# Expert blocks with the activation ahead of the next weights' split, longer weight runs and smaller scatters

**Trace summary.** The page is one execution under the profiler, slowest core; times in us unless marked ns, Lnnn a source line. Parts: engine busy times, 40 slices in busy tenths (PEclk is TensorE's granted clock), DMA queues, the critical chain, the costliest instruction groups (busy, mean ns, idle before and its releaser), DMA issues.

```text
span 445.6 us, 7911 instructions
## 1 busy us (share of the span) xinstructions
PE 370.9 (83%) x1837; PEld 291.4 (65%) x1837; DVE 365.4 (82%) x790; ACT 278.7 (63%) x452; POOL 185.0 (42%) x306
## 2 busy tenths in 40 slices
PE   4899889999999998672599999999999999898000
PEld 4687768887777786451477777777777777666000
DVE  3999888999999987787599989998999999886032
ACT  3635446565655654354489988888888899875000
POOL 5312334544445433424826544545554465223200
PEclk9999999999999999885699999999999999999755
DMA  8993876565212110111399999999999999983598
GB/s 274 335 233 98 315 226 206 173 185 170 82 63 72 49 49 33 42 61 40 86 301 322 377 373 339 325 358 343 351 366 379 357 331 362 359 253 50 98 422 342
DMA packets 50009, 102.48 MB, mean 230 GB/s; under 512 B 6731, under 2 KB 7371, under 8 KB 49968
## 3 DMA queue, kind: packets, MB, share of 16 engines
q1 hardware_dynamic: 42496, 90.68, 58.0%
q0 software_dynamic: 6752, 11.15, 12.0%
q10 hardware_dynamic: 720, 0.21, 0.2%
HBM read 88.40 MB, written 19.32 MB: 242 GB/s over the span
## 4 chain that ended last, share of the span: by engine, by line
PE 29%; DVE 11%; issue 6%; DMA 5%; ACT 4%; SPq 1%; ACTq 1%; POOLq 0%; DVEq 0%
PE bank L1724 17%; PE bank L1748 8%; DMA ring<-odd_sums 3%; ACT w_hi L887 3%; PE bank L1708 2%; PE bank L1733 2%; DVE m_all L1434 2%; DVE w_lo L1439 1%; DVE xn L1428 1%; DMA sums<-xt,row_idx 1%; ACT late L899 1%; DVE w_lo L1434 1%; DMA small<-token_rows,slot_row 1%; SPq L500 1%; DVE xnT_lo L1449 1%
## 5 line engine op out<-in xcount | busy, mean ns | idle before, releaser
L1434 DVE TENSOR_TENSOR w_lo<-ring,w_hi 128x1024 fp32r<-128x1024 f32 x38 | 46.3, 1218 | 2.8 <-DMA small<-token_rows,slot_row 2.8
L1439 DVE TENSOR_TENSOR w_lo<-ring,w_hi 128x1024 fp32r<-128x1024 f32 x37 | 45.0, 1216 | 0.0
L1434 DVE TENSOR_TENSOR m_all<-ring,m_all 128x1024 fp32r<-128x1024 f32 x36 | 43.8, 1217 | 0.7 <-ACT m_all L881 0.7
L1724 PE MATMUL bank<-m_all,late 128*128 128x512 f32 x144 | 41.1, 407 | 1.2 <-issue 1.2
L887 ACT CAST w_hi<-ring 128x1024 fp32r<-128x1024 f32 x37 | 38.5, 1040 | 0.0
L881 ACT CAST w_hi<-ring 128x1024 fp32r<-128x1024 f32 x38 | 38.1, 1057 | 0.0
L881 ACT CAST m_all<-ring 128x1024 fp32r<-128x1024 f32 x36 | 36.1, 1057 | 1.4 <-DMA ring<-in_L_ffn_w_gate_up_dram 1.2
L629 POOL DMA_INDIRECT small<-token_rows,slot_row x24 | 29.3, 1222 | 10.7 <-issue 10.7
L1560 PE MATMUL bank<-m_all,late 128*128 128x512 f32 x96 | 27.2, 428 | 5.7 <-ACT late L724 5.7
L1724 PEld LDWEIGHTS bank<-m_all,late 128*128 128x128 f32 x144 | 25.7, 188 | 7.2 <-issue 1.6
L1449 DVE TENSOR_TENSOR xnT_lo<-bank,late 128x256 fp32r<-128x256 f32 x37 | 15.7, 424 | 16.1 <-ACT late L899 15.7
(11 more groups left out here) (268 smaller groups left out, 1042.7 us busy)
## 6 DMA issues: line engine op xcount, KB each, us to landing
ring<-in_L_ffn_w_gate_up_dram SPq DMA_DIRECT2D x37, 1024.0 KB, 9.4
ring<-in_L_ffn_w_down_dram SPq DMA_DIRECT2D x37, 512.0 KB, 11.0
xt<-in_x_dram SPq DMA_DIRECT2D x53, 64.0 KB
sums<-h SPq DMA_DIRECT2D x12, 256.0 KB, 2.2
odd_sums<-h SPq DMA_DIRECT2D x12, 256.0 KB, 3.3
token_rows<-xf SPq DMA_DIRECT2D x11, 272.0 KB, 2.3
ring<-sums SPq DMA_DIRECT2D x4, 736.0 KB, 8.1
ring<-odd_sums SPq DMA_DIRECT2D x4, 736.0 KB, 9.4
```

The costliest lines, as they stand in the source:

```text
L1434: dve.tensor_tensor(wgu_lo[u][:, half, :], wgu[w][:, half, :], wgu_hi[u][:, half, :], ALU.subtract).then_inc(wgu_lo_ready, 1)
L1439: dve.tensor_tensor(wdn_lo[u], wdn[w], wdn_hi[u], ALU.subtract).then_inc(wdn_lo_ready, 1)
L1724: last = pe.matmul(p_gu[u][:, :], (xeT_lo if part == 1 else xeT)[u][:, k, :], (wgu_lo if part == 2 else wgu_hi)[u][:, k, :], start=(part = ...
```

**Old kernel.**

| | before |
|---|---|
| time, median of 3 runs | 449.5 us |
| profiled execution | 447.65 us |
| its span | 445.6 us |
| TensorE matmuls, busy | 370.9 us (83%) |
| VectorE busy | 365.4 us (82%) |
| ScalarE busy | 278.7 us (63%) |
| GpSimd busy | 185.0 us (42%) |
| 90 to 190 us (tiles): TensorE, VectorE, ScalarE busy | 91.27, 88.61, 53.98 us |
| 300 to 350 us (experts): TensorE, VectorE, ScalarE busy | 49.26, 45.55, 44.21 us |
| splitting of weights on ScalarE (1,024 columns) | 1,040 to 1,057 ns each, 3 in a block |
| low parts of weights on VectorE (1,024 columns) | 1,216 to 1,218 ns each, 3 in a block |

**Task.**

```python
# h: (1472, 512)
h = layer_norm(layer_norm(x, g1, b1) @ W + b, g2, b2)
h = h + attn(layernorm(h))           # a linear mix, then a residual and an rmsnorm
xf = layernorm(h)
scores = softmax(xf @ w_cls.T)       # 64 columns; the first 32 are real experts
topk_idx = top_k(scores + bias, 8)
w = chosen scores / their sum * 1.5
# each real expert e, for the tokens that chose it (256 at most):
gu = buf[e] @ w_gate_up[e]           # (rows, 512) @ (512, 512)
g, u = split(gu, 2)
y = (silu(g) * u) @ w_down[e]        # (rows, 256) @ (256, 512)
out[token] += w[token, e] * (1 + w_zero[token]) * y
h = h + out
```

**Change tried.** In the expert blocks ScalarE now does the silu of block e between the two halves of the gate-and-up split of block e+1, and the down split of block e moves from the end of the step before to just behind the copy of the transposed activation. VectorE multiplies silu by up ahead of all the low parts of e+1. Weights are laid out so that a partition holds four (two for down) neighbouring rows, 8 KB and 4 KB in one run in place of 2 KB; the transposes take every fourth (second) column to match. A scatter now has 32, 64 or 128 rows by the expert's count, in place of 64 or 128. In the tiles, ScalarE copies the transposed xn ahead of normalising x.

```diff
-                sp.dma_start(wgu[r], w_gate_up[bass.ds(e, 1)].rearrange("o (k p) n -> p (o k) n", p=P))\
+                sp.dma_start(wgu[r], w_gate_up[bass.ds(e, 1)].rearrange("o (p k) n -> p (o k) n", p=P))\
-                sp.dma_start(wdn[r], w_down[bass.ds(e, 1)].rearrange("o (k p) n -> p (o k) n", p=P))\
+                sp.dma_start(wdn[r], w_down[bass.ds(e, 1)].rearrange("o (p k) n -> p (o k) n", p=P))\
...
-                above = pool.value_load(many[0:1, e:e + 1], min_val=0, max_val=1)
+                above = pool.value_load(many[0:1, e:e + 1], min_val=0, max_val=2)
                 with pool.If(above > 0):
-                    add_rows(Step(0, e, RING), slots_of(e), P)
+                    with pool.If(above > 1):
+                        add_rows(Step(0, e, RING), slots_of(e), P)
+                    with pool.If(above < 2):
+                        add_rows(Step(0, e, RING), slots_of(e), FEW[1])
                 with pool.If(above < 1):
-                    add_rows(Step(0, e, RING), slots_of(e), FEW)
+                    add_rows(Step(0, e, RING), slots_of(e), FEW[0])
...
                 else:
+                    copy_T(s + -1, xn_transposed, p_xnT, xnT, attn_done, xnT_copied)
                     norm_x(s + 2)
-                    copy_T(s + -1, xn_transposed, p_xnT, xnT, attn_done, xnT_copied)
                     copy_xT(s + 1)
...
             def expert_step(e):
                 if not isinstance(e.i, int) or e.off > 0:
                     copy_actT(e + -1)
-                if_real(act_e, count, e + 1, split_gate_up)
+                    split_down(e)
+                if_real(act_e, count, e + 1, lambda b_: split_gate_up(b_, 0))
                 silu_gate(e)
-                if_real(act_e, count, e + 1, copy_xeT)
+                if_real(act_e, count, e + 1, lambda b_: (copy_xeT(b_), split_gate_up(b_, 1)))
                 if not isinstance(e.i, int) or e.off > 0:
                     weigh(e + -1, (e + -1).n)
-                if_real(act_e, count, e + 1, split_down)
...
                 low_down(e)
-                if_real(dve, count, e + 1, lambda b_: low_gate_up(b_, 0))
                 gate_times_up(e)
-                if_real(dve, count, e + 1, lambda b_: (low_xeT(b_), low_gate_up(b_, 1)))
+                if_real(dve, count, e + 1, lambda b_: (low_gate_up(b_, 0), low_xeT(b_), low_gate_up(b_, 1)))
...
-                    last = pe.transpose(p_xeT[u][:, k * P:(k + 1) * P], xe[r][:, k * P:(k + 1) * P], ident[:, :])
+                    last = pe.transpose(p_xeT[u][:, k * P:(k + 1) * P], xe[r][:, k:D:KD], ident[:, :])
...
-                    last = pe.transpose(p_actT[u][:, k * P:(k + 1) * P], act[u][:, k * P:(k + 1) * P], ident[:, :])
+                    last = pe.transpose(p_actT[u][:, k * P:(k + 1) * P], act[u][:, k:I:KI], ident[:, :])
```

More of the change, by code:

```diff
@@ L91, in audio_tower @@
     HALVES = CAP // P
-    FEW = P // 2
+    FEW = (P // 4, P // 2)
     LO = 16
@@ L224, in audio_tower @@
         slot_row = sb("slot_row", [P, E * HALVES], U32)
-        many = sb("many", [1, E], I32)
+        many, some = sb("many", [1, E], I32), sb("some", [1, E])
         over, over_at = sb("over", [E, 1], BF16), sb("over_at", [E, E], BF16)
@@ L873, in _, with split_gate_up @@
             tile_steps(act_e, step)
[L875 to L881, removed]
+            def split_gate_up(b_, k):
+                u, w, half = b_.slot(2), b_.slot(WRING), slice(k * KD // 2, (k + 1) * KD // 2)
+                if k == 0:
+                    act_e.wait_ge(wgu_loaded[w], b_.turn(WRING) * 16 + 16)
+                    wait(act_e, gu_done, b_.n - 1)
+                act_e.copy(wgu_hi[u][:, half, :], wgu[w][:, half, :]).then_inc(wgu_hi_ready, 1)
             def split_down(b_):
@@ L916, in _ @@
             act_e.wait_ge(attn_done, TILES)
-            split_gate_up(Step(0, 0, RING))
+            split_gate_up(Step(0, 0, RING), 0)
+            split_gate_up(Step(0, 0, RING), 1)
             split_down(Step(0, 0, RING))
@@ L937, in over_block @@
                 copy_actT(b_ + -1)
+                with act_e.If(j.n < count):
+                    split_down(b_)
                 with act_e.If((j + 1).n < count):
-                    split_gate_up(b_ + 1)
+                    split_gate_up(b_ + 1, 0)
                 with act_e.If(j.n < count):
@@ L943, in over_block @@
                     copy_xeT(b_ + 1)
+                    split_gate_up(b_ + 1, 1)
                 weigh(b_ + -1, over_expert(act_e, j + -1))
-                with act_e.If((j + 1).n < count):
-                    split_down(b_ + 1)
                 stand(act_e)
@@ L1421, in _ @@
             links.chain(dve.tensor_scalar(over[:, :], p_attn[0:E, 2 * E:2 * E + 1], float(P), None, ALU.is_gt))
-            dve.tensor_scalar(many[:, :], p_attn[0:1, 0:E], float(FEW), None, ALU.is_gt).then_inc(over_ready, 1)
+            links.chain(dve.tensor_scalar(some[:, :], p_attn[0:1, 0:E], float(FEW[0]), None, ALU.is_gt))
+            dve.scalar_tensor_tensor(many[:, :], p_attn[0:1, 0:E], float(FEW[1]), some[:, :], ALU.is_gt, ALU.add).then_inc(over_ready, 1)
             def gate_times_up(b_):
@@ L1484, in over_block @@
                     low_down(b_)
+                    gate_times_up(b_)
                 with dve.If((j + 1).n < count):
                     low_gate_up(b_ + 1, 0)
-                with dve.If(j.n < count):
-                    gate_times_up(b_)
-                with dve.If((j + 1).n < count):
                     low_xeT(b_ + 1)
```

**Estimate beforehand.** TensorE alone was to pace the expert blocks: 0.16 us on 36 blocks saves 5.8 us, less 1 us for transfers, plus 1 us for a wait on weights, giving 443.7 us, range 438.5 to 448.9.

**After the run.** The kernel now needs 2.5% less time.

The kernel takes 438.29 us (median of 4 runs, 437.75 to 438.91) against 449.13 us of the kernel before in the same comparison (448.61 to 449.55). The ratio is 0.9747, with a 95% interval of 0.9724 to 0.977. The profiled execution took 437.75 us against 447.65 us, its span 436.1 us against 445.6 us.

What follows compares the result with a forecast made beforehand.

Steps and rivals of the forecast that it cites:

- TensorE's wait in the expert blocks: Expert blocks: activation transposes wait for VectorE's product, behind a low part of 1.2 us; without this TensorE alone sets the pace.
- a block's four groups need 4.99 us, so the difference is 0.16 us: Expert blocks: 5.15 us a block against 4.99 us with nothing in between; 0.16 us on 36 blocks is 5.8 us.
- a cost of 1 us was charged for the faster pace: Expert stage: transfers must carry 3% more per microsecond at the faster pace, so 1 us of gain is given back.
- 1 us credited for one late weight: Expert stage: a wait on weights of 1.2 us, shown once on the page, adds 1 us of gain.
- The rival: Expert stage: 8 KB packets delay gathers and scatters to over two blocks; a block takes 5.25 us, 453 us; slower 0.08.
- I expect nothing from it: Tiles: TensorE's wait of 0.55 us goes without gain, as VectorE's own order fills the 12.6 us of a tile.
- The tail: End of the kernel: forecast to stay as before, with no gain or loss.

**Why the prediction was right or wrong.**

The forecast was 443.7 us, from 438.5 to 448.9 us; the measured 438.29 us lies just below. The direction and the mechanism in the expert blocks held, and the gain, 10.8 us, was nearly twice the 5.8 us that was forecast.

**The main cause: TensorE's wait in the expert blocks.** The forecast said that the transposes of the activation wait for a product that stands behind the next weights' work on ScalarE and VectorE, and that without it TensorE alone sets the pace. That is what happened: with the full change the waits of TensorE's weight loads for this product went from 13.6 us in 31 of 37 blocks to 0.6 us in one, and a block from 5.152 to 4.906 us, 7.1 us over 29 blocks. With only the order of ScalarE and VectorE changed, blocks fell to 4.85 us until weights came late.

**The step that failed: "a block's four groups need 4.99 us, so the difference is 0.16 us".** The term was mis-sized; the measured difference is 0.246 us. The 4.99 us were the durations of the four groups of one block in the kernel before (gate and up, the transposes of the rows, down, the transposes of the activation), and that block still had the wait in it. Its two last transposes stood there with 0.33 us, and the trace has their weight loads waiting 0.33 us for the product:

```profile
381.74 0.20 PEld L1733 LDWEIGHTS bank<-ident,xn 128*128 128x128 f32 x2 [0.33 <-DVE xn L1428]
```

They took 0.22 us once only the order had been changed, and then the same groups repeat every 4.84 us. A chain in the old kernel gives the time of a block that was still waiting and not the floor. The row to read was another: the waits of the weight loads, 13.6 us over the stage (0.37 us for each of 37 blocks), which bounds what this wait can cost, and of which matmul busy time shows little (49.26 of 50 us busy before, 50.00 after). The Trainium skill says in "Perfetto Trace Analysis", section "Identifying the Most-Contended Engine", that matmul busy time is no good measure of how close TensorE is to its limit, and that the busy time of weight loads is one. The trace agrees: with the order alone they went from 37.09 to 40.29 of 50 us (250 to 300 us) where matmuls went only from 49.22 to 50.00.

The gain was 5.0 us larger than forecast. Of these, 2.5 us lie in this term over 29 blocks, 0.9 us in the last five blocks, 1.0 us in a charge for transfers that did not come, 0.4 us in the tiles and the end together, and 1.3 us in the traced execution of the kernel before, which was faster than the timed ones. The first two blocks took 1.1 us of it back.

**Transfers: a cost of 1 us was charged for the faster pace, and 1 us credited for one late weight.** This missed their part. With the order alone the kernel took 446.23 us, 3.2 us below the 449.38 us of before: after seventeen blocks at 4.85 us weights came late, and ScalarE waited 9.5 us for them in all. With the long runs added it took 442.12 us, with 0.2 us of such waits, and the stretch from the third to the last block fell to 167.96 us, from 177.85 us before and 173.94 us with the order alone. With the full change it is 168.01 us, so the smaller scatters add nothing there once the runs are long. In place of the long runs they did about as well: the order with the smaller scatters took 441.69 us, which can't be told from 442.12 us, but spread over 5.5 us where the long runs spread over 0.8 us, with 4.7 us of waits for weights in its slowest execution. The long runs alone took 449.61 us and the smaller scatters alone 448.39 us, neither a change that can be told from none. So order and long runs are worth 3.2 and about 0 us apart, and 7.2 us together. The last five blocks, where the kernel before already ran late (two took 6.37 and 6.04 us), gave 2.7 us, not the 1 us that was credited; the order alone and the long runs alone gave 0.6 and 0.5 us there.

**The rival.** Packets of 8 KB were to hold up gathers and scatters to more than two blocks, with 453 us. Their landing did grow, from 6.2 to 7.4 us before to 5.8 to 8.2 us in the kernel after (300 to 330 us), which stays under two blocks of 4.9 us, and behind the first block TensorE waited for no gather.

**Tiles: "I expect nothing from it".** In the tiles ScalarE now copies the transposed rows ahead of its next normalising. Nothing came of it in the steady steps, which kept 12.6 us, as forecast. The forecast missed one early tile step, which fell from 10.88 to 9.63 us since VectorE's queue is not full there and the path runs through TensorE, which had waited 2.21 us for that copy. Changed alone, the tiles' part took 447.0 us against 449.38 us (ratio 0.9903 to 0.9967).

The wait had a second price. In the traces of the three kernels with the new order of the blocks and the old tiles, the granted clock fell behind it, to 0.57 to 0.61 in the mean from 68 to 72 us, and the early step took 12.3 to 12.5 us; the copy first takes both away. This is most of what lies between 7.2 us for order and long runs and 10.8 us for everything: the traced spans of the two kernels, 440.5 and 436.1 us, differ by 4.4 us, of which 2.7 us lie in this step and none from the third block to the last. That rests on one trace of each kernel, as no run has the full change without the tiles' part. Why the clock stayed at 1.00 behind the same wait in three other traces (the kernel before, the long runs alone, the smaller scatters alone) is open.

**What was left out.** The forecast put no price on the transposes that read every fourth or second column. They cost about 0.05 us a block: 4.90 us with order and long runs, 4.85 us with the order alone, which would be 1.9 us over 37 blocks. With the layout alone, at the old order, it was 0.04 us a block. The tail kept its 25 us, as forecast.

**What to carry to other kernels.**

Where an engine runs at 98% of a stretch, take its floor from waits summed over the whole stretch (for TensorE those of the weight loads) and not from the chain of a block that still waits. Two limits that lie close together, here a block of TensorE and the transfers of one block, have to be moved together: the order alone gave 3.2 us, the long runs alone nothing, and both 7.2 us. And a wait that is harmless in the steady state of a pipeline can still cost time while it fills, here 1.25 us by itself and 2.7 to 2.8 us where TensorE's clock fell behind it.

**What the runs showed of the hardware.**

**Weights in long runs take less engine time for a byte.** DMA queue rows (packets, MB, share of 16 engines) from 250 to 300 us, first with the order alone, then with the long runs added:

```profile
q1 hardware_dynamic: 8064, 15.85, 83.4%
```

```profile
q1 hardware_dynamic: 2874, 15.71, 78.4%
```

15.85 MB in 83.4% of 16 times 50 us are 23.8 GB/s for one engine, and 15.71 MB in 78.4% are 25.0 GB/s, 5% more with packets of 5.5 KB than with 2 KB. The Trainium skill, "DMA: Bandwidth & Descriptors", section "Why small descriptors are slow (HBM only)", gives each packet about 3 cycles over its 32-byte beats and each operation 32 bytes of metadata. An estimate from these figures of the page is about 4% between runs of 2 KB and the mix of 8 and 4 KB; the 5% of the weights' queue in the trace is near it. The packets of the gathers and scatters took 24.1% of the engines' time beside the long runs and 22.6% beside the short ones, for the same 2.6 MB, so over both queues the long runs saved 2.6% of the engine time for a byte.

**A stepped read makes TensorE's weight load slower, even with a step of two.** Transposes of the activation by the trace's view of one source line (duration ns min/median/max), first with the order alone, then with the stepped columns:

```profile
L1732 PEld LDWEIGHTS bank<-ident,xn x74: 137/140/145, 224.6 to 408.5; 128*128 128x128 f32 x74
```

```profile
L1732 PEld LDWEIGHTS bank<-ident,xn x74: 193/198/219, 226.6 to 404.6; 128*128 128x128 f32 x74
```

Every second float32 costs 198 for 140 ns; every fourth, in the transposes of the rows, 204 to 207 for 140 to 141 ns. The Trainium skill, "SBUF — State Buffer", section "Door 1: The DMA port swizzle (why `[64,N]` ≈ `[32,N]`)", holds that two accesses to the same 16-byte line absorb the memory's latency, by which a step of two float32 would cost nothing. Here the measurement differs from it, and it decides.

**A wait of 2.2 us can be followed by a lower clock of TensorE.** Windows from 66 to 68 us (in which TensorE waits) and from 68 to 72 us, with the columns length, busy time of PE, PEld, DVE, ACT and POOL, clock, DMA share, GB/s. First the kernel before, then the one with the order alone:

```profile
66.00:68.00 2.00, 1.16 (x5) 0.97 (x6) 1.32 (x5) 2.00 (x5) 0.99 (x3) 1.00 0.79 232
68.00:72.00 4.00, 4.00 (x23) 3.16 (x22) 3.79 (x8) 2.10 (x5) 1.38 (x5) 1.00 1.08 368
```

```profile
66.00:68.00 2.00, 0.79 (x3) 0.67 (x4) 1.33 (x5) 2.00 (x4) 0.78 (x2) 1.00 0.80 221
68.00:72.00 4.00, 4.00 (x14) 3.07 (x12) 3.79 (x7) 0.85 (x2) 1.25 (x4) 0.59 1.06 385
```

The 0.59 is a mean over a stretch in which the clock stood at its lower level (0.50, 1.2 GHz, from 70 to 72 us) for a part of the time. Four matmuls of 128x512 took 1.91 us there for 1.10 us at the full clock, and TensorE did 14 matmuls in these 4 us for 23 in the kernel before. It fell in three of the six traces that have this wait.
